# Last attention layer: last two groups' residual rows joined by TensorE, odd heads copied by ScalarE, statistics ahead of all final scaling, one turn moved

**Profiler page.** One profiled execution on the slowest core, in us unless ns is written; L12 is line 12 of the kernel. 1 busy time (PEld: TensorE's weight loads), 2 busy tenths in 40 slices (PEclk: granted clock), 3 DMA queues, 4 the chain that ended last, 5 costly groups with the idle time before them and its releaser, 6 DMA issues.

```text
span 243.9 us, 8794 instructions; the slowest of 8 cores (242.8 to 244.3 us)
## 1 busy us (share of the span) xinstructions
PE 225.1 (92%) x3844; PEld 208.1 (85%) x3844; DVE 168.9 (69%) x351; ACT 143.9 (59%) x238; POOL 78.8 (32%) x88
## 2 busy tenths in 40 slices
PE   6298999999999999999999999999999999999930
PEld 6197889999999999999999899799999989988730
DVE  2478976986956848566686556657672766788985
ACT  2444697768758758466684596359257448354610
POOL 2010756365454351430512402160431212132412
PEclk9679999999999999999999999999999999999996
DMA  5913607006004000000000000000000000000010
GB/s 102 329 54 116 169 7 173 3 4 215 5 12 163 7 3 0 3 3 3 4 3 4 3 3 0 3 3 3 3 0 3 4 0 3 3 3 22 4 40 25
DMA packets 6056, 9.16 MB, mean 38 GB/s; under 512 B 1761, under 2 KB 3809, under 8 KB 6018
## 3 DMA queue, kind: packets, MB, share of 16 engines
q1 hardware_dynamic: 6018, 8.60, 12.2%
HBM read 8.07 MB, written 0.52 MB: 35 GB/s over the span
## 4 chain that ended last, share of the span: by engine, by line
PE 83%; DVE 9%; DMA 3%; issue 2%; ACT 1%; POOL 0%; POOLq 0%; SPq 0%; DVEq 0%
PE ps_ring L225 15%; PE ps_ring L227 13%; PE ps_ring L226 13%; PE ps_ring L641 12%; PE ps_o L612 7%; PE ps_ring L581 7%; PE ps_s L555 6%; PE ps_ring L515 3%; PE ps_s L570 3%; DMA raw_a<-in_wqk 3%; PE ps_o L627 2%; DVE orow L905 2%; PE ps_ring L484 2%; PE ps_ring L491 1%; DVE prob L971 1%
## 5 line engine op out<-in xcount | busy, mean ns | idle before, releaser
L1082 POOL TENSOR_TENSOR prob<-prob,ssum 128x1024 f32<-128x1024 f32 (+1 forms) x24 | 38.8, 1617 | 93.9 <-DVE ssum L978 93.9
L734 ACT ACTIVATE qk<-ps_ring 128x512 f32<-128x512 f32 (+1 forms) x65 | 38.4, 593 | 15.1 <-PE ps_ring L227 13.6
L964 DVE TENSOR_REDUCE smax<-ps_s 128x16 f32<-128x1024 f32 (+1 forms) x24 | 25.1, 1045 | 16.7 <-PE ps_s L555 13.0
L734 ACT ACTIVATE ot<-ps_o 128x1024 f32<-128x1024 f32 x16 | 16.4, 1024 | 27.6 <-PE ps_o L612 27.6
L734 ACT ACTIVATE vt<-ps_ring 128x512 f32<-128x512 f32 x48 | 27.8, 596 | 3.9 <-PE ps_ring L227 3.1
L976 DVE TENSOR_REDUCE ssum<-prob 128x16 f32<-128x1024 f32 (+1 forms) x24 | 24.7, 1031 | 6.3 <-ACT prob L766 6.1
L971 DVE TENSOR_TENSOR prob<-ps_s,smax 128x1024 f32<-128x1024 f32 (+1 forms) x24 | 25.1, 1045 | 0.7
L766 ACT ACTIVATE prob<-prob 128x1024 f32<-128x1024 f32 (+1 forms) x24 | 22.0, 918 | 5.0 <-DVE prob L971 4.9
L225 PE MATMUL ps_ring<-xt_hi,w_self_lo 128*128 128x256 f32 x64 | 19.9, 311 | 5.1 <-DVE xt_lo L837 5.1
L581 PE MATMUL ps_ring<-ident,prob 128*128 128x128 f32 x160 | 21.5, 274 | 0.0
L581 PEld LDWEIGHTS ps_ring<-ident,prob 128*128 128x128 f32 x160 | 18.1, 140 | 1.0
(11 more groups left out here) (122 smaller groups left out, 582.9 us busy)
## 6 DMA issues: line engine op xcount, KB each, us to landing
raw_a<-in_wqk SPq DMA_DIRECT2D x4, 256.0 KB, 6.9
raw_a<-in_wv SPq DMA_DIRECT2D x1, 512.0 KB, 7.3
wo_self<-in_wo SPq DMA_DIRECT2D x1, 512.0 KB, 7.8
raw_b<-in_wq SPq DMA_DIRECT2D x1, 512.0 KB, 5.1
wo_cross<-in_wo SPq DMA_DIRECT2D x1, 512.0 KB, 4.8
raw_a<-in_wq SPq DMA_DIRECT2D x1, 512.0 KB, 4.0
raw_b<-in_w_geglu SPq DMA_DIRECT2D x1, 512.0 KB, 4.9
raw_b<-in_wo SPq DMA_DIRECT2D x1, 512.0 KB, 5.8
```

Of the source, the lines that this page charges most:

```text
L734: return act.activation(dst, src, ACT.Copy)
L964: dve.tensor_reduce(top, ps, AX_X, ALU.max).then_inc(max_done, 1)
L1082: pool.tensor_tensor(p, p, ssum[:, u % 2, 0:a.heads].unsqueeze(2).to_broadcast([P, a.heads, SEQ]), ALU.mult).then_inc(prob_ready, 1)
```

**Old kernel.**

| | before |
|---|---|
| time, median of 3 runs | 247.11 us (246.65 to 247.82) |
| profiled execution: time | 247.42 us |
| profiled execution: span of the cores | 242.8 to 244.3 us, the page is the slowest |
| granted TensorE clock, mean of a core | 0.967 to 0.986 |
| busy share of the span | PE 92%, VectorE 69%, ScalarE 59%, GpSimd 32% |
| chain that ended last | PE 83%, VectorE 9%, DMA 3% |
| VectorE's last instruction ends | 242.25 us |

**Computes.**

```python
score = jnp.einsum('bhqd,bhkd->bhqk', Q, K) / math.sqrt(D)
score = jnp.where(mask, score, -jnp.inf)
attn = jax.nn.softmax(score, axis=-1)
ctx = jnp.einsum('bhqk,bhkd->bqhd', attn, V).reshape(B, -1, H * D)
out = ctx @ Wo + img_embed
mu = jnp.mean(out, axis=-1, keepdims=True)
var = jnp.var(out, axis=-1, keepdims=True)
return (out - mu) * jax.lax.rsqrt(var + EPS) * gamma + beta
```

**Modification.**

- For groups 2 and 3 (`joined`) TensorE puts x into the output's PSUM bank by a product with the identity, ahead of the even heads; ScalarE copies the odd heads' sums to `orow` (`odd_heads`), and VectorE adds the even half to that in one pass of two instructions.
- Group 2's residual moves from step 11, slot 2 to slot 1, ahead of group 1's final scaling; its statistics come right behind it, and its final scaling moves behind the last group's statistics.
- `centre` runs right behind the statistics of its group, at the end of the step, instead of right ahead of `scale_out` in the next one; for the last two tiles it moves behind both tiles' statistics.
- In step 11, slot 2, unit 22's turn runs between the two halves of unit 23's values instead of behind both.
- `orow` holds all 4 groups, and the statistics of each of the last norms have buffers of their own.

```diff
@@ -90,19 +90,27 @@
 FFN_NORM, END_NORM = 2 * NG, 3 * NG
+LAST_STEP = LAST.first + NG - 1
+def joined(v):
+    return LAST_STEP - 1 <= v <= LAST_STEP
 def norm_slots(m):
     if m < FFN_NORM:
         return (m - 2, 0), (m - 2, 1)
     ready = m - FFN_NORM + CROSS.first + 1 if m < END_NORM else m - END_NORM + LAST.first + 1
-    return (ready, 3), (ready + 1, 0 if m < END_NORM else 1)
+    if m < END_NORM:
+        return (ready, 3), (ready + 1, 0)
+    return ((ready, 3), (ready + 1, 1)) if ready < LAST_STEP else ((ready, 1), (ready + 1, 3))
 NORMS = range(END_NORM + NG - 1)
 TAIL_NORMS = range(END_NORM + NG - 1, END_NORM + NG + 1)
-LAST_STEP = LAST.first + NG - 1
 FFN_NORMS = range(FFN_NORM, END_NORM)
 STATS_AT = {norm_slots(m)[0]: m for m in NORMS}
 ROWS_AT = {norm_slots(m)[1]: m for m in NORMS}
...
@@ -160,6 +173,8 @@
     p, u, f = s // 2, 2 * v + s // 2, ffn_group(v)
     turn = [use for w in turned(v, s) for use in turns(w)]
     uses = [("gate", f, 0), ("gate", f, 1)] if p == 1 and f is not None else []
+    if (v, s) == (LAST_STEP, 2):
+        return [("value", u, 0), *turns(u - 1), ("value", u, 1), *turns(u)]
     if late(v):
         if p == 0 and attn(v + 1) is LAST:
             uses.append(("head", v + 1))
...
@@ -270,9 +285,10 @@
         smax = sb("smax", [P, 2, 16])
         ssum = sb("ssum", [P, 2, 16])
         stats = sb("stats", [P, TPG, 6])
-        moments = sb("moments", [P, TPG, 2])
-        rstd = sb("rstd", [P, TPG])
-        varp = sb("varp", [P, TPG])
+        moments = sb("moments", [P, 1 + NG, TPG, 2])
+        rstd = sb("rstd", [P, 1 + NG, TPG])
+        varp = sb("varp", [P, 1 + NG, TPG])
         eps = sb("eps", [P, TPG])
         carrier = sb("carrier", [P, 1])
         mhalf = sb("mhalf", [P, TPG])
...
@@ -284,7 +300,7 @@
         mask_i = sb("mask_i", [P, ROWS], I32)[CD:CD + 1, :]
         hidden = sb("hidden", [P, FC, TOK])
         gate_t = sb("gate_t", [P, FC, TOK])
-        orow = sb("orow", [P, 2, TPG, D])
+        orow = sb("orow", [P, NG, TPG, D])
         w_split = {a.name: hi_lo(f"w_{a.name}", [P, 24, P]) for a in (SELF, CROSS)}
...
@@ -457,10 +477,9 @@
             for m in (*NORMS[END_NORM:], *TAIL_NORMS):
                 g, tiles = norm_group(m), norm_tiles(m)
                 sp.wait_ge(rows_ready, m + 1)
-                sp.dma_start(orows[:, g * TPG + tiles[0]:g * TPG + tiles[-1] + 1, :], orow[:, g % 2, tiles[0]:tiles[-1] + 1, :])\
-                    .then_inc(out_sent[g % 2], 16)
-            for p in range(2):
-                sp.wait_ge(out_sent[p], 16 * (NG // 2 + p))
+                sp.dma_start(orows[:, g * TPG + tiles[0]:g * TPG + tiles[-1] + 1, :], orow[:, g, tiles[0]:tiles[-1] + 1, :])\
+                    .then_inc(out_sent, 16)
+            sp.wait_ge(out_sent, 16 * (NG + 1))
         @block.tensor
         def _(pe):
...
@@ -620,13 +639,18 @@
                     wait(pe, resid_done, group(v))
                 if u == UNITS - 1:
                     pe.wait_ge(shifted, UNITS)
+                if joined(v):
+                    for e in range(2):
+                        part = slice(64 * e, 64 * e + 64)
+                        pe.matmul(last_bank(u)[0:64, e * HALF + p * D:e * HALF + (p + 1) * D], ident[part, part],
+                                  x[part, group(v) * TPG + p, :], start=True, stop=False)
                 for m in range(4):
                     for e in range(2):
                         for c in range(2):
                             part, h, at = slice(64 * e, 64 * e + 64), 2 * m + c, (2 * m + c) * SEQ
                             mm = pe.matmul(last_bank(u)[64 * c:64 * c + 64, e * HALF + p * D:e * HALF + (p + 1) * D],
                                            pt[part, u % 2, at:at + SEQ], vt[part, u % 2, h * D:(h + 1) * D],
-                                           start=(m == 0), stop=(m == 3))
+                                           start=(m == 0 and (c == 1 or not joined(v))), stop=(m == 3))
                             if m == 3:
                                 mm.then_inc(pv_done, 1)
...
@@ -658,10 +682,13 @@
                             if p == 1:
                                 for use in value_uses(u):
                                     values(use)
+                                    if v == LAST_STEP:
+                                        turn(("turn", u - 1 + use[2], 0))
                         else:
                             for use in q[0:2]:
                                 queries(use)
-                        for w in turned(v, s):
+                        for w in turned(v, s) if (v, s) != (LAST_STEP, 2) else []:
                             for use in turns(w):
                                 turn(use)
                         for use in FOLDS.get((v, s), []):
...
@@ -773,6 +800,14 @@
                 copy(ot[:, :, :].rearrange("p j (e q) -> p e j q", e=2),
                      ps_o[:, :].rearrange("p (e j q) -> p e j q", e=2, j=8)).then_inc(ot_copied, 1)
+            def odd_heads(v, tiles):
+                g, n, at = group(v), len(tiles), tiles[0] * D
+                act.wait_ge(pv_done, pv_total(2 * v + tiles[-1]))
+                for e in range(2):
+                    copy(flat(orow[64 * e:64 * e + 64, g, tiles[0]:tiles[0] + n, :]),
+                         last_bank(2 * v + tiles[-1] if n < TPG else 2 * v)[64:128, e * HALF + at:e * HALF + at + n * D]).then_inc(odd_copied, 1)
             split_self(0)
             split_self(1)
             for v in STEPS:
...
@@ -800,6 +835,11 @@
                     if not gated:
                         for w in scored(v, s):
                             exps(w)
+                    if (v, s) == (LAST_STEP, 1):
+                        odd_heads(v - 1, range(TPG))
+                    if (v, s) == (LAST_STEP + 1, 2):
+                        for m in TAIL_NORMS:
+                            odd_heads(v - 1, norm_tiles(m))
                     if (v, s) == (-2, 3):
                         split_self(2)
                         split_self(3)
...
@@ -896,18 +937,26 @@
                 g, n = group(v), len(tiles)
                 dve.wait_ge(pv_done, pv_total(2 * v + tiles[-1]))
                 ring_read(dve, [("down", g)])
-                wait(dve, out_sent[g % 2], 16 * (g // 2))
                 at = tiles[0] * D
+                bank = last_bank(2 * v + tiles[-1] if n < TPG else 2 * v)
+                if joined(v):
+                    for e in range(2):
+                        dst = flat(orow[64 * e:64 * e + 64, g, tiles[0]:tiles[0] + n, :])
+                        dve.wait_ge(odd_copied, odd_total(g, tiles) + e + 1)
+                        ins = dve.tensor_tensor(dst, bank[0:64, e * HALF + at:e * HALF + at + n * D], dst, ALU.add)
+                    ins.then_inc(resid_done, 1)
+                    return
                 for c in range(2):
                     for e in range(2):
                         rows = slice(64 * e, 64 * e + 64)
-                        dst = flat(orow[rows, g % 2, tiles[0]:tiles[0] + n, :])
-                        ins = dve.tensor_tensor(dst, last_bank(2 * v + tiles[-1] if n < TPG else 2 * v)[64 * c:64 * c + 64, e * HALF + at:e * HALF + at + n * D],
+                        dst = flat(orow[rows, g, tiles[0]:tiles[0] + n, :])
+                        ins = dve.tensor_tensor(dst, bank[64 * c:64 * c + 64, e * HALF + at:e * HALF + at + n * D],
                                                 dst if c else flat(x[rows, g * TPG + tiles[0]:g * TPG + tiles[0] + n, :]), ALU.add)
                         if c == 0:
                             ins.then_inc(half_added, 1)
                     if c == 0:
-                        dve.wait_ge(half_added, 2 * (g + 1 if n == TPG else NG + tiles[0]))
+                        dve.wait_ge(half_added, 2 * (g + 1))
                 ins.then_inc(resid_done, 1)
             def products(use):
...
@@ -997,22 +1046,20 @@
                                 turn_out(dve, copy, use)
                             elif use[0] in ("fold_qk", "fold_last"):
                                 low(use)
-                        if s == 2 and attn(v - 1) is LAST:
-                            if v <= LAST_STEP:
-                                last_residual(v - 1, range(TPG))
-                            else:
-                                for m in TAIL_NORMS:
-                                    last_residual(v - 1, norm_tiles(m))
-                                    norm_stats(m)
-                                    centre(m)
-                                for m in TAIL_NORMS:
-                                    scale_out(m)
+                        if s == 2 and attn(v - 1) is LAST and v < LAST_STEP:
+                            last_residual(v - 1, range(TPG))
+                        if (v, s) == (LAST_STEP + 1, 2):
+                            for m in TAIL_NORMS:
+                                last_residual(v - 1, norm_tiles(m))
+                                norm_stats(m)
```

(34 more changed lines are left out.)

**After the run.** New time over old: 0.9854, so faster.

The changed kernel takes 243.87 us (median of four runs, 243.43 to 244.37) against 247.47 us (246.65 to 248.40) of the kernel before beside it: a ratio of 0.9854, 95% interval 0.9811 to 0.9897. The forecast of 243.9 was met, but by two errors that cancel; the rest of this text shows which. One execution of the kernel before that stands beside the first four experiments was slow (274.31 us, the cores of one die 257 to 272) and is left out of their ratios.

What follows compares the result with a forecast made beforehand. VectorE was taken to bound the stretch the change touches. Gains of 1.7 (earlier products) and 1.6 (shorter stretch after them) less 0.1 (centring) made 3.2, so from 247.11 to 243.9 us, range 242.8 to 245.5.

Steps and rivals of the forecast that it cites:

- The earlier start of the last products: Unit 22's product on TensorE: group 2's residual ends near 231.4 instead of 234.31, so it starts earlier; gain 1.7 us.
- One detail: Unit 22's product waits only for its turn's copy, which ends near 232.1, and starts near 232.7 instead of 234.44.
- From there to VectorE's end: From the start of unit 22's product to VectorE's end: 6.2 us instead of 7.8, gain 1.6.
- The last term: VectorE's final scaling: 0.65 us for group 2, and 1.6 for centre and scale of the last two tiles with issue.
- The cost of centring ahead of the softmax: Centring ahead of the next step's softmax may push the last scores' maximum by some 0.1 to 0.2 us.
- The worst case: Centring of two groups at 1.61 us wholly on the chain, plus late copies by ScalarE: about 247.7; slower had 0.03.
- The other half of the worst case: ScalarE's odd copies hold up the last values' and turns' copies by another 0.7 us.
- The final store keeps its 2.05: At the end of the kernel, the final store was to take 2.05 us, unchanged.
- the forecast of 3.2: Whole kernel: gains of 1.7 and 1.6 us less 0.1 for earlier centring give 3.2, so 243.9.

Runs made afterwards that it cites:

- the first four experiments: The changed kernel without the join, 244.40 us; with the old order, 244.77; with group 2's final scaling back ahead, 243.24; with unit 22's turn put back, 244.08.

**Why the prediction was right, and where it was not.**

The main cause of the gain is VectorE's queue at the end of the kernel. Measured from the first score maximum of step 11 to VectorE's last instruction, the stretch took 16.17 us before and takes 12.38 now. With the new order alone (adds in two passes again, no copies by ScalarE) it took 13.26; with the join alone (old order) 13.71. So neither the order nor the halved adds is the whole of it: 2.91 and 2.46 of 3.79, with 1.58 in common. The times agree: 0.9912 and 0.9932 of the kernel before, and 0.9854 with both.

1. **The earlier start of the last products (1.7 forecast) was right in size and reason.** They started 8.36 us after the first maximum, having waited 1.91 us for group 2's residual, which stood behind group 1's centring and scaling; now they start at 6.48, 1.88 earlier. The moved turn is part of it: with it put back they start at 6.84. One detail was off: they wait for no copy any more but only for their place in TensorE's queue, right behind the last transposes.

2. **From there to VectorE's end the forecast had 6.2 instead of 7.8; it is 5.9.** From the products' start to ScalarE's first copy it took 1.47 (1.25 forecast), from there to the first add 0.40 (0.3), the adds and statistics of two tiles 2.13 (2.36), scaling of group 2 and of the two tiles 1.89 (2.25). The last term was the most mis-sized: I had summed centre and scale one after the other at full length with issue, and the timeline shows each starting 0.07 to 0.09 before the one ahead of it ends, wherever it does not read that one's output.

3. **The cost of centring ahead of the softmax (0.1 to 0.2 forecast) is nil.** The maximum of step 11 waited 0.60 for its scores before; centring now fills that gap:

```profile
225.42 0.66 DVE L914 SCALAR_TENSOR_TENSOR orow<-orow,moments,vecs 128x128 f32<-128x128 f32 x2
226.00 0.68 DVE L1013 TENSOR_REDUCE smax<-ps_s 128x8 f32<-128x512 f32 x1
```

   From the first scores of the kernel to this maximum it is 205.91 us, and 205.98 before, though the join of one unit already lies in that stretch.

4. **The worst case, centring of two groups at 1.61 each on the path, did not come, because centring left GpSimd's company.** Centring of group 1 took 1.61 between 230.36 and 231.97 while GpSimd scaled probabilities (229.73 to 231.82), and 1.61 again with the join alone; at its new place it takes 0.66. Group 2's residual now stands beside that scaling and takes 0.85, as long as its second pass took without GpSimd beside it, 0.87. The Trainium skill, "SBUF — State Buffer", section "Who interferes with whom", says that a VectorE instruction with two inputs in SBUF contends with a GpSimd instruction that reads SBUF, and one with at most one SBUF input outside the two-port modes does not. The traces agree for GpSimd's scaling: centring reads the rows and gamma from SBUF (1.61 against 0.66), the residual one input from PSUM (0.85 against 0.87). For GpSimd's short instructions they show no cost: the last two tiles' centring takes 0.34 each, the first beside a root of 128x1 that also reads SBUF (236.93 to 237.49), the second with GpSimd done. The other half of the worst case, ScalarE's copies of the odd heads holding up the last copies by 0.7, did not come either: the products wait for no copy. VectorE waits 0.55 for these copies ahead of group 2's residual, which is still done 0.7 before the products start.

5. **"The final store keeps its 2.05" was the step that failed.** From VectorE's end to the end of the span it was 2.06 us at the median core and is 2.55, and 3.44 on the slowest. Not the closer stores do it: with group 2's scaling and store moved ahead of the last residuals it stayed at 2.48. One packet of the instruction queue q14 does: it now lands among the last store's packets and takes 0.57 to 1.86 us, and the span ends 1.2 to 1.3 us behind it on every core; that the last rows wait for it on its DMA engine is inferred. With 16 tiny instructions more at the start of VectorE's program the packet started 4.8 to 4.9 us ahead of the end and the store's end was 2.00 on the median core, 2.05 at most; with the same on ScalarE it stayed at 2.44. The Trainium skill, "Runtime: NRT & Kernel Launch", section "Instruction fetch mechanics", has each engine fetch its next instructions over its own DMA queue, at a cost that it calls mostly hidden. That VectorE's length moves the packet agrees. Hidden it is from VectorE, which ends at 12.36 with the packet moved away and at 12.38 without, but not from the store, which ends 0.49 later at the median core. And q14 is not VectorE's alone: 16 instructions more on VectorE moved four of its eight packets, 16 more on ScalarE three others.

So the forecast of 3.2 stands beside 3.79 gained in VectorE's queue less 0.49 lost in the store, 3.30: the mechanism was right, a gain under-sized by 0.6 and a loss not seen made up for each other. Between the kernels' times the difference is 3.6 with an interval of 2.5 to 4.7 (1.03% to 1.89% of 247.47), which holds 3.3. What the time has beyond the slowest core's span was 1.8 to 3.1 us in the runs of the kernel before; I have no explanation for it. In the two profiled executions the slowest span fell by 2.5 us and the time by 3.75, so that the forecast came within 0.1 us of the measured time is luck.

One part of the change does not pay: group 2's final scaling behind the last statistics. With it back ahead of the last group's residuals VectorE ended at 12.06 instead of 12.38, a gain too small to show in the times (0.9866 of the kernel before against 0.9854).

**What to carry to other kernels.**

In the drain of a kernel one engine's program order is the path: put first what another engine or a buffer waits for, and let work that nobody waits for fill the gaps; shortening the first kind and moving it earlier gain in part the same time, so neither is to be booked twice. Read a change of a few microseconds from an event inside the trace to the last instruction, core by core, since the opening spreads the cores by 1.6 to 1.7 us, about half of what this change is worth. Then look at what stands behind the last instruction: a few instructions more or fewer can put an instruction packet among the last store's packets.

**What the runs showed of the hardware that I had not expected.**

- An instruction packet can sit in the way of the last store: one q14 packet took 1.86 us of one DMA engine on core 2 where the others on that core took 0.3 to 0.6, and the last rows trickled in at 18 GB/s, 1.0 us after the rest.
- 16 instructions more at the start of VectorE's program moved four of the eight q14 packets (on core 1 from 36.7, 116.2, 190.5 and 237.7 us to 17.2, 103.4, 178.3 and 234.7) and left the other four within 1 us; 16 more on ScalarE moved three others and left those four in place. The last one starts when VectorE has begun 440 to 448 of its instructions, whether the program has 445 of them, 451 or 461.
